# Moving convolutions, pool products and half a projection within TensorE's order of a hybrid scan, experts and pooling kernel

## What was changed

On TensorE the four convolutions of the next sequence move from B1 5, B1 7, B2 4, B2 7 to B1 6, B2 2, B2 6, B3 2. On ScalarE the second and fourth are copied out of the bank at pair 3 of B2 and of B3 in place of pair 0, behind the slot's last gelus. The first half of the output projection goes from B0 6 to B0 5. The products of the pooling attention's head logits go from A0 7 to A0 6.

```diff
@@ ScalarE, among
-                if slot in ("B2", "B3") and p and pair == 0:
+                if slot in ("B2", "B3") and p and pair == 3:
                     keep_conv(i + 1, 1 - q, 1 if slot == "B2" else 3)
@@ TensorE, chains
                 if h:
-                    if at in (("B0", 6), ("B0", 7)):
-                        project(i, q1, unit - 6)
+                    if at in (("B0", 5), ("B0", 7)):
+                        project(i, q1, unit // 7)
...
-                    if (mslot, unit) == ("A0", 7):
+                    if (mslot, unit) == ("A0", 6):
                         head_logits(i)
...
-                    if at in (("B1", 5), ("B1", 7), ("B2", 4), ("B2", 7)):
-                        prep_conv(i + 1, (0 if slot == "B1" else 2) + unit // 7)
+                    if at in CONVS:
+                        prep_conv(i + 1, CONVS.index(at))
...
             AHEAD = 1
+            CONVS = [("B1", 6), ("B2", 2), ("B2", 6), ("B3", 2)]
```

## The computation

```python
# state space layer (16 states, 256 inner channels, 4 taps)
xi, z = split(xn @ in_w.T); xs = silu(causal_conv(xi, conv_w) + conv_b)
dt, B, C = split(xs @ xproj_w.T); delta = softplus(dt * dt_w + dt_b)
h_t = exp(delta_t * A) * h_(t-1) + delta_t * B_t * xs_t;  y_t = sum_n h_t * C_t
x = x + ((y + xs * D) * silu(z)) @ out_w.T      (on top of the norm's own residual)
# experts (8, two chosen, hidden 256), twice with the same weights
x = x + sum over the two chosen: gate_e * (gelu(n @ w1[e]) @ w2[e])
# pooling attention (16 heads of 8 channels)
w = n @ Wqkv.T; Pi = softmax over heads of (temp * sum_d w_normed^2)
x = x + (-(w * Pi) / (1 + sum_n Pi_norm * w^2)) @ Wout.T + bout
```

## Baseline

| | before |
|---|---|
| median time | 1844.05 us |
| profiled execution's own time | 1843.87 us |
| its span in the trace | 1842.0 us |
| VectorE (DVE) busy | 1525.9 us, 83% |
| TensorE (PE) busy | 1500.5 us, 81% |
| ScalarE (ACT) busy | 1282.6 us, 70% |
| chain that ended last, by engine | PE 43%, DVE 37%, issue 10%, DMA 5%, ACT 4% |
| transfers, mean rate | 130 GB/s |

### Profiler output for the unedited kernel

The page is one execution under the profiler, slowest core; times in us unless marked ns, Lnnn a source line. Parts: engine busy times, 40 slices in busy tenths (PEclk is TensorE's granted clock), DMA queues, the critical chain, the costliest instruction groups (busy, mean ns, idle before and its releaser), DMA issues.

```text
span 1842.0 us, 21268 instructions
## 1 busy us (share of the span) xinstructions
PE 1500.5 (81%) x7346; PEld 968.7 (53%) x7346; DVE 1525.9 (83%) x2216; ACT 1282.6 (70%) x2327; POOL 350.5 (19%) x420
## 2 busy tenths in 40 slices
PE   6363356966688999789988998799988887999998
PEld 3120023533355666456655565566655665777776
DVE  3999999899999989998999989998999999413220
ACT  3454445863678778777977787777877785676865
POOL 0001101220122212222222222212222222211222
PEclk9675578977798999899998999899999998999999
DMA  3257645984488668976798669876797787543444
GB/s 94 57 114 145 140 103 109 190 170 91 96 161 159 119 129 171 175 135 126 151 181 155 129 121 184 161 133 126 149 190 139 140 160 136 106 79 59 69 81 80
DMA packets 86698, 240.06 MB, mean 130 GB/s; under 512 B 7565, under 2 KB 34240, under 8 KB 67520
## 3 DMA queue, kind: packets, MB, share of 16 engines
q0 software_dynamic: 58320, 223.37, 63.8%
q1 hardware_dynamic: 28272, 15.34, 2.9%
HBM read 11.14 MB, written 4.19 MB: 8 GB/s over the span
## 4 chain that ended last, share of the span: by engine, by line
PE 43%; DVE 37%; issue 10%; DMA 5%; ACT 4%; POOL 0%; POOLq 0%; DVEq 0%; ACTq 0%
DVE hs L926 13%; PE ffn_bank L1347 12%; PE ffn_bank L1359 10%; DVE hs L938 7%; DVE hs L916 7%; PE prep_bank L1269 5%; PE bc_bank L1359 4%; DMA ypost<-hs 4%; PE bc_bank L1307 3%; PE bc_bank L1347 2%; DVE fn L968 1%; ACT wout_tmp L616 1%; PE side_bank L1334 1%; PE prep_bank L1277 1%; DVE du L904 1%
## 5 line engine op out<-in xcount | busy, mean ns | idle before, releaser
L926 DVE TENSOR_TENSOR_SCAN hs<-dA,hs 128x1024 f32<-128x1024 f32 x256 | 571.7, 2274 | 0.2
L1347 PE MATMUL ffn_bank<-fnT,w1s 128*128 128x512 f32 x928 | 481.2, 638 | 67.6 <-ACT hid L624 52.1
L1359 PEld LDWEIGHTS ffn_bank<-w2s,hid 128*128 128x128 f32 x3328 | 411.9, 195 | 32.9 <-issue 22.6
L1359 PE MATMUL ffn_bank<-w2s,hid 128*128 128x128 f32 x3328 | 412.4, 278 | 0.0
L1307 PE MATMUL bc_bank<-bcs,sel 96*128 96x512 bf16 x512 | 215.4, 428 | 219.2 <-DVE hs L916 183.4
L624 ACT ACTIVATE hid<-ffn_bank 128x512 f32<-128x512 f32 x464 | 267.4, 599 | 101.7 <-PE ffn_bank L1347 98.9
L1347 PEld LDWEIGHTS ffn_bank<-fnT,w1s 128*128 128x128 f32 x928 | 182.2, 203 | 265.9 <-issue 150.1
L938 DVE TENSOR_TENSOR hs<-hs,bc_bank 128x1024 f32<-128x1024 f32 x256 | 301.3, 1213 | 23.6 <-PE bc_bank L1307 22.8
L451 POOL DMA_DIRECT2D ypost<-hs x128 | 109.5, 855 | 1108.2 <-DVE hs L938 1091.3
L616 ACT ACTIVATE wout_tmp<-ffn_bank,wt 128x128 f32<-128x128 f32 x832 | 236.2, 379 | 119.0 <-PE ffn_bank L1359 118.8
L462 POOL DMA_DIRECT2D xres<-wout_tmp x256 | 240.9, 1062 | 371.4 <-ACT wout_tmp L616 331.9
(11 more groups left out here) (187 smaller groups left out, 1377.8 us busy)
## 6 DMA issues: line engine op xcount, KB each, us to landing
ypost<-hs POOLq DMA_DIRECT2D x128, 1024.0 KB, 7.1
xres<-wout_tmp POOLq DMA_DIRECT2D x256, 256.0 KB, 7.7
delta<-aux POOLq DMA_DIRECT2D x14, 1024.0 KB, 13.3
delta<-soft POOLq DMA_DIRECT2D x7, 1024.0 KB, 13.3
piX<-in_x SPq DMA_DIRECT2D x8, 512.0 KB, 4.3
xres<-in_x SPq DMA_DIRECT2D x8, 512.0 KB, 10.7
out<-xres SPq DMA_DIRECT2D x8, 512.0 KB, 7.3
w1s<-in_w SPq DMA_DIRECT2D x1, 1024.0 KB, 6.4
```

The costliest lines, as they stand in the source:

```text
L926: last = nc.vector.tensor_tensor_scan(h[:, dh, :], dA[j % 3][:, dh, :], h[:, dh, :], 0.0, ALU.mult, ALU.add)
L1347: nc.tensor.matmul(ffn_bank[bank][:, :], w1s[:, e, fc * P:(fc + 1) * P], fnT[f][:, th * BANK:(th + 1) * BANK], start=True, stop=True).then ...
L1359: last = nc.tensor.matmul(ffn_bank[bank][:, tb * C:(tb + 1) * C], hid[:, v, fc, tb * P:(tb + 1) * P], w2s[:, e, fc, :], start=(fc == 0), s ...
```

## Measured

Change in run time: -0.42%.

| | before | after |
|---|---|---|
| median time, 6 runs each, same session | 1844.26 us | 1836.16 us |
| ratio after / before (95% interval) | | 0.9958 (0.9948 to 0.9968) |
| span of the profiled execution | 1842.0 us | 1834.6 us |
| VectorE (DVE) busy | 1525.9 us | 1528.8 us |
| TensorE (PE) busy | 1500.5 us | 1502.1 us |

The account below looks back on a forecast made before the run. TensorE and VectorE were taken to alternate, with work unevenly spread. Half of 31.4 us, most of 12.2 and 7 x 1.0 made some 33 us; less a third given back, about 21 us net, so 1823 us, range 1806 to 1845.

Parts of the forecast that it names:

- Waits of VectorE behind whole convolutions: VectorE waits 1.79 and 2.71 us for broadcasts queued behind 3.70 us convolutions; moving these puts VectorE some 3.5 us ahead by B2's end.
- The work is not too much there, only unevenly spread: TensorE's 2.46 us stop in B3 has room for a moved convolution; about half of 31.4 us of broadcast waits goes.
- A third given back: Of some 33 us won, a third returns to ScalarE, the accumulating transfers, or waits later in an iteration.
- The projection: Output projection's first half a unit sooner removes most of L956's wait, 12.2 us in 8 cases, 1.5 us each.
- The logits: Head logits a unit sooner remove part of L1018's wait, 22.5 us in 7 cases; 7 x 1.0 us counted in the total.
- Times seven iterations: A good iteration gains 6.5 us, times seven 45; the iteration read was called worse than the mean, the whole pool 66 us.

## Review

### Why the prediction was right in its direction and too large by more than twice

**The main cause of the measured outcome.** One of the three moves made the gain: the products of the pooling attention's head logits, one unit of TensorE's order sooner. Alone they took the kernel from 1842.47 to 1836.20 us (ratio 0.9964, 0.9949 to 0.9979), as far as the whole change within the intervals (0.9958, 0.9948 to 0.9968). It isn't the clock: the mean granted clock of its six executions was 0.899 to 0.903, that of before 0.899 to 0.904. The four convolutions, moved alone with their copies, gave 1842.11 us against 1842.47 (ratio 0.9998), and the first half of the output projection alone, a unit sooner, 1844.38 (ratio 1.0009). The three alone add up to 4.7 us, which the noise doesn't part from the 8.1 us measured together.

**Waits of VectorE behind whole convolutions: right.** The prediction read waits of 1.79 and 2.71 us for broadcasts queued behind convolutions of 3.7 us, and said that VectorE would stand 3.5 us ahead by the end of B2. With the convolutions alone it stood 4.5 us ahead at B3 in the fifth iteration, 1.2 of them because the projection's wait was missing there; in the sixth, which has that wait, it stood 3.3 us ahead.

**"The work is not too much there, only unevenly spread": this is the step that failed.** The prediction took TensorE's one idle time of 2.46 us in B3 for room that the moved convolutions could fill, and so counted half of the 31.4 us of broadcast waits as won. The broadcast waits fell by 6.0 us, and the convolutions alone won nothing that can be measured. In the fifth iteration with the convolutions alone, VectorE met waits that weren't there before, 0.46 and 1.50 us for broadcasts in A0, then longer ones for the logits (2.5 us in place of 1.7) and the attention's output (1.1 us), until nothing of 4.5 us was left. The stretch from B1 to A0 took 95.3 us with and without the move. TensorE did fill the 3.0 us in which it had waited for VectorE, but its waits for ScalarE rose from 1.0 to 4.6 us, so that it was idle for no less than before (4.5 us and 3.8).

What does remove these waits is less work on TensorE. With two of four taps left out of each convolution, which takes 45.8 us from TensorE's convolutions (113.9 to 68.1 us), the time fell by 28.7 us with the convolutions in their old places, and the broadcast waits from 31.4 to 5.6 us; in the new places it fell by about as much, 27 us below the kernel after. So TensorE's amount of work is a limit there. That the order counts for nothing is not shown: the order of one ScalarE copy seems to be worth some us (below), and how much of the convolutions' lost lead each of TensorE's work and ScalarE's lateness takes is open.

The Trainium skill, in "Perfetto Trace Analysis", section "Identifying the Most-Contended Engine", warns that TensorE's busy share is a poor measure of how near it is to its roof, because pipelined instructions look smaller in the trace. Here the share, 69.37 of 72.5 us from B1 to B3, was a poor measure of the order's slack for another reason: some 1.5 us of it were a stretch of half clock in B3 that cost VectorE nothing (last section). The same page, under "Optimization Strategy", says that the most contended engine can change over the time of a kernel. The stretches agree: in B1 to B3 before, TensorE is busy for 96% and VectorE for 90%; in A2 and A3 TensorE is busy for 38.14 of 47.9 us and VectorE for 46.99.

**A third given back: too little.** The prediction let a third of 33 us go back, to ScalarE among others. By the whole-execution waits, 20 us were won and 10 came back in other waits, with 2.9 us more busy time of VectorE. (Two thirds of 33 are 22 and not the 21 us written, which changes nothing.) That ScalarE takes a part is borne out by TensorE's waits above. With ScalarE's second and fourth copy one pair sooner, ahead of the slot's last two gelus, the kernel took 1830.63 us, 11.7 under its own before in place of 8.1, and one wait of TensorE for ScalarE in B3 fell from 1.24 to 0.67 us. The intervals of the two ratios overlap, so the size of this part stays open.

**The projection: wrong.** "Most of 12.2 us" was counted. With the move alone its 1.2 us in the fifth iteration went, and came back within one slot: a broadcast wait grew by 0.6 us and a wait for ScalarE's part of the norm of 0.6 us was new. Over the execution the wait fell by 3.5 us in the whole change, and the move alone gained nothing.

**The logits: right, the size a little low.** Seven times 1.0 us was counted for a unit sooner; the wait fell by 10.5 us. Five iterations had it at 1.65 to 2.29 us, and a unit of TensorE, some 2 us, was enough to take away at least 1.2 us of each. It is kept better than the convolutions' lead because it lies at the end of the full stretch: in A1 and A2 it is TensorE that waits for VectorE, before for 2.4 us ahead of the attention's second output half and 1.5 us at a broadcast in A2. Even so some of it came back: the waits for the attention's output grew from 12.1 to 15.4 us with the logits alone, in full iterations by 1.0 to 1.2 us where they stand at all.

**"Times seven iterations": wrong.** Only four iterations have the full load of experts, attention and preparation with waits of 6.7 us for broadcasts; the first three had 1.2 us or none. The prediction saw that its iteration was worse than the mean and went by the total of 31.4 us, so this cost it little.

### What to carry to other kernels

Before counting a queue's reordering as a gain, look at the whole stretch up to the serving engine's next large idle time. A lead that the served engine wins early in it is partly backlog of the serving one, and the idle time that a moved piece fills can come back as a wait for a third engine: here TensorE's wait for VectorE became a wait for ScalarE. A wait at the end of such a stretch, just ahead of where the serving engine idles, was the one worth taking away here. Busy time holds time at half clock, so a busy share isn't yet the work. When one engine's order is the same in two kernels, subtract the start times of its n-th instructions: gains and losses then show slot by slot. They are those of two single executions, though, so do it for more than one iteration, and leave it to the medians whether the edit made them.

### What the runs showed of the hardware

The same sequence of TensorE's idle times met another clock in two executions. Around the start of slot B1 of the eighth iteration, TensorE waits 1.02, 1.58 and 0.78 us in both kernels. Before, the granted clock stays full, after it is at the lower level for some 7 of the next 12.8 us, and VectorE, which waits 1.22 and 0.67 us for broadcasts, loses 3.1 us of its lead, of which 2.7 came back by the end of that iteration. TensorE's timeline, before and after, the same two matmuls:

```profile
1421.86 1.12 PE L1347 MATMUL ffn_bank<-fnT,w1s 128*128 128x512 f32 x2 [0.78 <-ACT hid L624]
```

```profile
1412.63 2.08 PE L1347 MATMUL ffn_bank<-fnT,w1s 128*128 128x512 f32 x2 [0.78 <-ACT hid L624]
```

The windows of that stretch, before and after (the clock is the third number from the end, 1.00 against 0.73, a mean of the 2.4 and the 1.2 GHz level):

```profile
1420.40:1430.00 9.60, 8.82 (x42) 5.34 (x41) 9.50 (x11) 7.80 (x16) 1.39 (x3) 1.00 0.82 154
```

```profile
1411.20:1424.00 12.80, 12.02 (x43) 6.60 (x42) 9.86 (x11) 7.92 (x16) 1.88 (x3) 0.73 0.63 120
```

The runs with the logits, the convolutions or the projection alone don't have this loss. The Trainium skill, in "TensorE: Matmul & The Clock Gate", section "What's actually happening", says that the gate's timing runs freely and isn't tied to a kernel's start, so that the same kernel can warm up at another point in another run. The two timelines agree with it; no run here shows the same kernel with and without this stretch. At 3 us it is a third of the effect of this change, so that a difference of that size between two profiles is no evidence for either.

Half clock where TensorE waits for VectorE anyway cost nothing. Behind its wait of 2.46 us in B3, TensorE runs at the lower level for a while in each of the four full iterations before. With the logits alone, the fourth iteration has the same wait and keeps the full clock. B3 takes 24.9 us either way: TensorE is busy for less and waits 1.67 us in place of 0.49 for VectorE's next norm. Over whole executions the convolutions alone had a granted clock of 0.905 to 0.910 against 0.899 to 0.904 before, with no change of the time. The rows are B3 of the fifth iteration before, and of the fourth with the logits alone:

```profile
868.10:893.00 24.90, 21.96 (x103) 14.74 (x102) 24.21 (x43) 21.86 (x39) 5.14 (x6) 0.93 0.67 127
```

```profile
664.20:689.10 24.90, 20.50 (x103) 13.14 (x102) 24.21 (x44) 21.88 (x39) 5.15 (x6) 1.00 0.67 127
```

Half clock where VectorE is about to need TensorE goes with a wait. Slot A1 of the full iterations takes 29.7 to 29.8 us, or 30.8 to 31.1 us where VectorE waits 0.7 to 1.2 us for the attention's output. That wait stands in 8 of the 32 such slots of the eight profiles here, of four different kernels, and comes and goes between iterations of one execution. The granted clock over A1 was 0.91 or 0.92 in six of the eight and 0.95 in two; in the 24 without the wait it was 0.95 to 1.00. No run sets the clock alone, so this is a pattern and not a test.
